# Value projections ahead of the turned keys, fewer warm-up products, shared rows and a later context split in an attention kernel on eight cores

## What was changed

The warm-up products on TensorE go from 14, 6, 10 and 3 to 11, 0, 2 and 0. The first three of four value projections move from between the key maxima to the front, behind the second half of the key projections, and ScalarE moves their results between the roundings of the keys. The last four key tiles are rotated in one pass, and the second rounding of the keys is done in two halves. The load of the exponential's table moves behind the rounding of the queries, the rounding of the tokens behind the gates' exponentials. The form products move ahead in the list, and the first query projection from beat 4 to before the beats. The first maxima product waits for one of four copied queries instead of all. In the groups 0, 2 and 3, no longer in group 0 alone, VectorE copies two of the four rows of maxima and ScalarE the others. In the steps 1 to 6 VectorE makes the output gates ahead of the context's split.

```diff
--- before.py
+++ after.py
@@ -49,9 +49,11 @@
 BEATS = NG * NT
 LEAD = 2
 
-WARM, WARM_MORE = 14, 6
+WARM = 11
 
 ROWS_BEAT = NT - 2
+
+SHARED = (0, 2, 3)
 
 EARLY, LATE, GATE_PACE = 17, 20, 1.15
 
@@ -70,9 +72,9 @@
 
     maxima = [("X", g, t, j) for g in range(NG) for t in range(NQ) for j in range(GH)]
     per = NQ * GH
-    before = [maxima[0], ("I", 0), maxima[1], ("I", 2), maxima[2], ("I", 4), maxima[3], ("I", 6), ("W",), maxima[4],
-              ("K", 1, 0), maxima[5], ("K", 1, 1), maxima[6], maxima[7], ("F", 0), ("rows", 0), maxima[8],
-              maxima[9], ("F", 1)]
+    before = [maxima[0], ("I", 6), maxima[1], ("W",), maxima[2], ("F", 0), maxima[3], ("F", 1), maxima[4],
+              ("K", 1, 0), maxima[5], ("K", 1, 1), maxima[6], maxima[7], ("rows", 0), maxima[8], ("Q", 0),
+              maxima[9]]
     rest = maxima[per + LEAD:]
     beside = [rest[b:b + 1] for b in range(BEATS)]
     items = second_layer_order(0)
@@ -86,13 +88,13 @@
         beside[LATE + n * left // len(late)].append(item)
     for g in range(NG - 1):
         beside[(g + 1) * NT + 2].insert(0, ("B", g))
-    for b, item in ((0, ("K", 2, 0)), (1, ("K", 2, 1)), (2, ("G", 3)), (4, ("Q", 0)), (5, ("K", 3, 0)), (7, ("Q", 1)), (8, ("K", 3, 1)), (11, ("Q", 2)), (14, ("Q", 3))):
+    for b, item in ((0, ("K", 2, 0)), (1, ("K", 2, 1)), (2, ("G", 3)), (5, ("K", 3, 0)), (7, ("Q", 1)), (8, ("K", 3, 1)), (11, ("Q", 2)), (14, ("Q", 3))):
         beside[b].append(item)
     return before, beside
 
 
 
-FRONT = [("K", 0, 0), ("K", 0, 1)]
+FRONT = [("I", 0), ("I", 2), ("I", 4), ("K", 0, 0), ("K", 0, 1)]
 
 
 ROUNDS = {3: (0, 0), 7: (0, 1), 21: (1, 0), 23: (1, 1)}
@@ -522,9 +524,9 @@
         find_roots(0)
         find_roots(1)
         move_tokens(0)
-        act.activation(primed[:, :], eps_s[:, :], ACT.Exp)
         move_tokens(1)
         round_queries()
+        act.activation(primed[:, :], eps_s[:, :], ACT.Exp)
 
         def round_tokens(part):
 
@@ -538,8 +540,13 @@
 
             ts = slice(c * NT // 2, (c + 1) * NT // 2)
             act.wait_ge(k_rotated, c + 1)
-            k = turn_a[:, ts, :].rearrange("p t (h a e) -> p (t h) a e", a=1, e=HD1).broadcast_to([P, NT // 2 * NH1, 2, HD1])
-            act.activation(both_high(ks, ts, 0), k, ACT.Copy).then_inc(k_hi_made, 1)
+            k = turn_a[:, ts, :].rearrange("p t (h a e) -> p (t h) a e", a=1, e=HD1)
+            high = both_high(ks, ts, 0)
+            if c == 0:
+                act.activation(high, k.broadcast_to([P, NT // 2 * NH1, 2, HD1]), ACT.Copy).then_inc(k_hi_made, 2)
+            else:
+                for a in range(2):
+                    act.activation(high[:, :, a:a + 1, :], k, ACT.Copy).then_inc(k_hi_made, 1)
 
         def move_keys(g, k):
             act.activation(k_t[:, g, k * HALF:(k + 1) * HALF], drain(("K", g, k)), ACT.Copy).then_inc(st_freed, 1)
@@ -555,12 +562,13 @@
             act.activation(q_f[:, hs, :].rearrange("p h n -> p (h n)"), bank, ACT.Copy)
             act.activation(q_hi[:, hs, :].rearrange("p h n -> p (h n)"), bank, ACT.Copy).then_inc(st_freed, 1)
 
-        for c in range(2):
-            round_keys(c)
-            if c == 0:
-                round_tokens(0)
+        round_keys(0)
+        move_projected(0)
+        round_keys(1)
+        move_projected(2)
         for k in range(2):
             move_keys(0, k)
+        move_projected(4)
 
         def find_chances():
 
@@ -597,7 +605,7 @@
         def put_rows(g):
 
             bank = drain(("rows", g))
-            for j in range(GH if g else GH // 2):
+            for j in range(GH // 2 if g in SHARED else GH):
                 ins = act.activation(q_t[j * SLOT:j * SLOT + 1, g, j, :], bank[j * SLOT:j * SLOT + 1, 0:QS], ACT.Copy)
             ins.then_inc(st_freed, 1)
 
@@ -646,6 +654,8 @@
             beside([item])
             if item == ("I", NT - 2):
                 find_chances()
+            if item == ("I", NT - 2):
+                round_tokens(0)
             if item == ("K", 1, 1):
                 round_tokens(1)
             if item[0] == "rows":
@@ -726,6 +736,9 @@
 
             n = ST_AT[key]
             wait(pe, st_freed, n - SINGLES + 1)
+            for k, g in enumerate(SHARED):
+                if g and n == ST_AT["rows", g] + SINGLES:
+                    pe.wait_ge(rows_shared, k + 1)
             return st_at(n)
 
         def keep_warm(count, place=pv):
@@ -752,7 +765,6 @@
         pe.wait_ge(bias_put, 2)
         put_bias(keys_at[0][:, 0:HALF], NQ, QRY + P)
         put_bias(keys_at[0][:, HALF:WIDE], NT // 2 - NQ, QRY)
-        keep_warm(WARM_MORE)
         pe.wait_ge(ident_made, 1)
 
         def turn_tokens(k):
@@ -788,7 +800,10 @@
         turn_tokens(1)
         keep_warm(4, tokens_at[0])
         project_keys(1)
-        keep_warm(10)
+        project_values(0)
+        project_values(2)
+        project_values(4)
+        keep_warm(2)
 
         def turn_queries(g, bank):
 
@@ -800,7 +815,7 @@
         def turn_keys(g, k):
             if g == 0:
 
-                pe.wait_ge(k_hi_made, k + 1)
+                pe.wait_ge(k_hi_made, 2 * k + 2)
                 pe.wait_ge(k_lo_made, k + 1)
             bank = fill(("K", g, k))
             for c in range(NT // 2):
@@ -835,14 +850,13 @@
             ins.then_inc(st_filled, 1)
 
         turn_keys(0, 0)
-        keep_warm(3, st_at(2))
         turn_keys(0, 1)
 
         def room(n):
 
             wait(pe, d_freed, n - PAIRS + 1)
             if n == 0:
-                pe.wait_ge(k_read, NT // 2)
+                pe.wait_ge(k_read, 3)
             return d_at(n)
 
         def product(bank, l_hi, l_lo, r_hi, r_lo):
@@ -861,6 +875,8 @@
                 else:
                     pe.wait_ge(q_spread_wide, 1)
                 pe.wait_ge(st_freed, ST_AT["K", g, 1] + 1)
+            if (g, t, j) == (0, 0, 1):
+                pe.wait_ge(q_spread_first, GH)
             bank = room(D_AT["X", g, t, j])
             for k in range(2):
                 cols = slice(k * HALF, (k + 1) * HALF)
@@ -1055,8 +1071,8 @@
             if t == 0:
 
                 pe.wait_ge(st_freed, ST_AT["rows", g] + 1)
-                if g == 0:
-                    pe.wait_ge(rows_shared, 1)
+                if g in SHARED:
+                    pe.wait_ge(rows_shared, SHARED.index(g) + 1)
             for k in range(2):
                 bank = fill(("beat", b, k))
                 for c in range(2):
@@ -1144,13 +1160,12 @@
                 return heads(keys_at[0][:, 0:HALF].rearrange("p (t n) -> p t n", t=2)[:, :, KEY:KEY + P])
             if t < NT // 2:
                 return heads(keys_at[0][:, HALF:HALF + 2 * P].rearrange("p (t n) -> p t n", t=2))
-            at = (t - NT // 2) * P
-            return heads(keys_at[1][:, at:at + 2 * P].rearrange("p (t n) -> p t n", t=2))
+            return heads(keys_at[1].rearrange("p (t n) -> p t n", t=NT // 2))
 
         def turn_keys(t):
 
             dve.wait_ge(keys_projected, min(t // 2, 2) + 1)
-            ts = slice(t, t + 2)
+            ts = slice(t, t + 2 if t < NT // 2 else NT)
             turn(projected(t), heads(turn_a[:, ts, :]), heads(turn_b[:, ts, :]), ts).then_inc(k_read, 1)
 
         qa, qb = heads(q_turned[:, 0, :].rearrange("p (t n) -> p t n", n=P)), heads(q_turned[:, 1, :].rearrange("p (t n) -> p t n", n=P))
@@ -1161,13 +1176,13 @@
 
         def add_turned(c):
             ts = slice(c * NT // 2, (c + 1) * NT // 2)
-            dve.wait_ge(k_read, (c + 1) * NT // 4)
+            dve.wait_ge(k_read, c + 2)
             dve.tensor_tensor(turn_a[:, ts, :], turn_a[:, ts, :], turn_b[:, ts, :], ALU.add).then_inc(k_rotated, 1)
 
         def split_keys(c):
 
             ts = slice(c * NT // 2, (c + 1) * NT // 2)
-            dve.wait_ge(k_hi_made, c + 1)
+            dve.wait_ge(k_hi_made, c + 2)
             dve.tensor_tensor(ks[:, ts, :, 1 + 2 * HD1:1 + 3 * HD1].bitcast(F32R), heads(turn_a[:, ts, :]),
                               ks[:, ts, :, 1:1 + HD1], ALU.subtract).then_inc(k_lo_made, 1)
 
@@ -1179,7 +1194,6 @@
         dve.tensor_tensor(qs[:, :, :, 1:1 + HD1].bitcast(F32R), qa, qs[:, :, :, 1 + HD1:1 + 2 * HD1],
                           ALU.subtract).then_inc(q_lo_made, 1)
         turn_keys(4)
-        turn_keys(6)
         add_turned(1)
         for c in range(2):
             split_keys(c)
@@ -1188,8 +1202,7 @@
         dve.wait_ge(q_turned_first, 1)
         for j in range(GH):
             rows = slice(j * SLOT, (j + 1) * SLOT)
-            ins = dve.tensor_copy(q_t[rows, 0, j, :], tokens_at[0][rows, 0:QS])
-        ins.then_inc(q_spread_first, 1)
+            dve.tensor_copy(q_t[rows, 0, j, :], tokens_at[0][rows, 0:QS]).then_inc(q_spread_first, 1)
 
         def cube(a):
             return a.rearrange("p (c e) -> p c e", e=E2)
@@ -1387,12 +1400,12 @@
                     work[item[0]](*item[1:])
 
 
-        def share_rows():
-            n = ST_AT["rows", 0]
+        def share_rows(g):
+            n = ST_AT["rows", g]
             dve.wait_ge(st_filled, n + 1)
```

(10 more changed lines are left out.)

## The program it belongs to

```python
x = L0_attn_x
xn = _layernorm(x, axis=-1)
x = x + _L0_attn_ref(xn, ...) + _L0_ffn_ref(xn, ...)

# _L0_attn_ref: 16 heads of 8 channels
q = q * cos + rotate_half(q) * sin
k = k * cos + rotate_half(k) * sin
scores = jnp.einsum('bhqd,bhkd->bhqk', q, k) / np.sqrt(HD).astype(np.float32)
attn = jax.nn.softmax(scores, axis=-1)
out = jnp.einsum('bhqk,bhkd->bhqd', attn, v)

# _L0_ffn_ref: 8 heads of 128 channels, 8 experts, the two best weighted by gates
gate_v = _get_sel_gate(x, sel_v_w, rs)
gate_o = _get_sel_gate(x, sel_o_w, rs)
xv = jnp.einsum('bsd,hedp->bshep', x, v_w.reshape(H, E, D, P))
v = jnp.einsum('bshep,bshe->bhsp', xv, gate_v)
att = jax.nn.softmax(jnp.einsum('bhqp,bhkp->bhqk', q, k) * SCALE, axis=-1)
ctx = jnp.einsum('bhqk,bhkp->bqhp', att, v)
weighted = ctx[:, :, :, None, :] * gate_o[..., None]
out = jnp.einsum('bshep,hepd->bsd', weighted, o_w.reshape(H, E, P, D))
```

## Where the time went without the edit

| | before |
|---|---|
| time, median of three runs | 277.0 us |
| profiled execution | 276.89 us |
| its span on the slowest core | 275.1 us |
| TensorE busy (matmul) | 262.3 us, 95% |
| VectorE busy | 215.7 us, 78% |
| GpSimd busy | 164.6 us, 60% |
| ScalarE busy | 159.0 us, 58% |
| TensorE waits for copies of rows into the queries | 0.9 + 0.8 + 0.8 us |
| first key maxima product starts | 22.02 us |
| first beat starts | 34.17 us |

### One profiled run, no edit

The page is one execution under the profiler, slowest core; times in us unless marked ns, Lnnn a source line. Parts: engine busy times, 40 slices in busy tenths (PEclk is TensorE's granted clock), DMA queues, the critical chain, the costliest instruction groups (busy, mean ns, idle before and its releaser), DMA issues.

```text
span 275.1 us, 4600 instructions; the slowest of 8 cores (273.7 to 275.1 us)
## 1 busy us (share of the span) xinstructions
PE 262.3 (95%) x1549; PEld 209.3 (76%) x1549; DVE 215.7 (78%) x621; ACT 159.0 (58%) x392; POOL 164.6 (60%) x118
## 2 busy tenths in 40 slices
PE   8988899898998999999999999999999999999983
PEld 8887676565676667878888878888888888888972
DVE  4798999699673728767987897988788888898576
ACT  2373897967769674834634643653562653555502
POOL 3462910322600850598597597777869859639982
PEclk9999999999999999999999999999999999999998
DMA  6800000020000200401202202012022001300000
GB/s 124 225 27 0 0 2 1 0 79 0 2 0 2 76 1 11 145 17 62 77 4 72 79 2 76 14 64 76 1 79 76 0 1 27 129 0 2 0 0 19
DMA packets 3480, 10.84 MB, mean 39 GB/s; under 512 B 385, under 2 KB 898, under 8 KB 3330
## 3 DMA queue, kind: packets, MB, share of 16 engines
q1 hardware_dynamic: 3312, 10.49, 12.8%
q10 hardware_dynamic: 146, 0.07, 0.1%
HBM read 10.43 MB, written 0.13 MB: 38 GB/s over the span
## 4 chain that ended last, share of the span: by engine, by line
PE 73%; DVE 11%; POOL 8%; ACT 4%; issue 3%; POOLq 0%; ACTq 0%; DVEq 0%
PE psum L850 14%; PE psum L852 14%; PE psum L851 14%; PE psum L976 8%; PE psum L1063 5%; PE psum L1046 5%; DVE max_pad L1254 5%; PE psum L867 4%; PE psum L735 3%; PE psum L916 2%; POOL p_sum L436 2%; POOL wo_lo L393 2%; ACT q_t L601 1%; POOL part L419 1%; PE psum L834 1%
## 5 line engine op out<-in xcount | busy, mean ns | idle before, releaser
L614 ACT ACTIVATE prod<-psum,gates 128x128 f32<-128x128 f32 x192 | 54.8, 371 | 51.1 <-PE psum L852 51.1
L1279 DVE SCALAR_TENSOR_TENSOR v_f<-psum,gates,v_f 128x128 f32<-128x128 f32 x256 | 69.6, 342 | 6.0 <-PE psum L852 6.0
L850 PE MATMUL psum<-wv_hi,x_hi 128*128 128x512 f32 x128 | 56.8, 444 | 0.9 <-ACT q_t L601 0.9
L852 PE MATMUL psum<-wv_lo,x_hi 128*128 128x512 f32 x128 | 50.5, 394 | 0.0
L851 PE MATMUL psum<-wv_hi,x_lo 128*128 128x512 f32 x128 | 50.3, 393 | 0.0
L1254 DVE TENSOR_REDUCE max_pad<-psum 128x1 f32<-128x1024 f32 x32 | 38.2, 1217 | 7.3 <-PE psum L867 7.2
L659 ACT ACTIVATE prob<-psum 128x512 f32<-128x512 f32 x64 | 34.5, 604 | 10.9 <-PE psum L1063 10.6
L1277 DVE TENSOR_SCALAR v_f<-psum,gates 128x128 f32<-128x128 f32 x64 | 19.5, 347 | 26.3 <-PE psum L852 26.2
L419 POOL TENSOR_TENSOR part<-prod 128x768 f32<-128x768 f32 x16 | 29.5, 1843 | 10.4 <-ACT prod L614 10.4
L388 POOL TENSOR_TENSOR wv_lo<-raw_v,wv_hi 128x1024 fp32r<-128x1024 f32 x8 | 19.1, 2393 | 24.6 <-ACT wv_hi L577 15.6
L436 POOL TENSOR_TENSOR p_sum<-prob 128x1024 f32<-128x1024 f32 x8 | 19.1, 2388 | 22.5 <-ACT prob L679 16.9
(11 more groups left out here) (166 smaller groups left out, 491.5 us busy)
## 6 DMA issues: line engine op xcount, KB each, us to landing
raw_v<-in_wv SPq DMA_DIRECT2D x8, 512.0 KB, 3.6
raw_o<-in_wo SPq DMA_DIRECT2D x7, 512.0 KB, 3.4
wqk_s<-in_wqk SPq DMA_DIRECT2D x1, 1024.0 KB, 6.3
x_all<-in_x SPq DMA_DIRECT2D x2, 256.0 KB, 3.9
raw_v<-in_wo SPq DMA_DIRECT2D x1, 512.0 KB, 5.5
w_in_s<-in_w_in SPq DMA_DIRECT2D x1, 256.0 KB, 5.2
out<-acc SPq DMA_DIRECT2D x1, 128.0 KB, 1.7
rest_s<-in_rest_in SPq DMA_DIRECT2D x1, 69.0 KB, 1.9
```

The costliest lines, as they stand in the source:

```text
L614: ins = act.activation(prod[:, t, e, :], bank[:, e * P:(e + 1) * P], ACT.Copy, scale=gates[:, col:col + 1])
L850: pe.matmul(bank, l_hi, r_hi, start=True, stop=False)
L852: return pe.matmul(bank, l_hi, r_lo, start=False, stop=True)
L1279: ins = dve.scalar_tensor_tensor(out=outs[side], in0=src, scalar=g, in1=outs[side], op0=ALU.mult, op1=ALU.add)
```

## A guess before measuring

Behind 100 us TensorE was taken to bound the kernel, so the gain had to come from the first 90 us: 1.3 us at the first rows, 0.9 us query projection, 1.3 us shared rows, 3.5 us; 273.5 us, between 271.8 and 275.6.

## On the chip

Run time went down by 1.3%.

The changed kernel takes 273.45 us (median of four runs, 272.97 to 273.72) against 276.97 us before: ratio 0.9872, 95% interval 0.9858 to 0.9885, 3.5 us less. In the profiled execution the slowest core's span is 271.9 us, before 275.1 us.

A forecast was written before the change was run, and what follows sets the result against it.

The forecast's parts named there:

- the warm-up products ahead of the transposes: Front, TensorE: with fewer of these, transposes are done some 2.5 us sooner; ScalarE's token copy gains 1.5 us.
- The stall of 0.5 us: Key maxima of the front: ScalarE's longer queue was expected to cost 0.5 us, leaving 1.3 us at the first rows.
- the gain at the first rows: First rows of maxima in the front: expected 1.3 us earlier, from maxima beginning about 1.8 us earlier less a 0.5 us stall.
- The 0.4 us that I gave to the merged rotation and the halved rounding: VectorE's key rotation in the front: one merged rotation and a halved rounding save perhaps 0.4 us.
- taking the value projections from between the maxima: Eight key maxima in the front: saves nothing, as VectorE paces them at 1.16 us each.
- one query projection fewer in the beats: Beats: one query projection moves to where a form product stood, saving 0.9 us of TensorE.
- shared rows: Third and fourth groups: sharing halves four ScalarE copies that TensorE waits for, 0.77 us in the third; 1.3 us in all.
- moving the context's split behind the output gates: Behind 100 us: worth nothing that could be seen, as TensorE is busy for 149.97 of 150 us.
- My way to a slower kernel: Front: fewer warm-ups keep TensorE slow through the maxima, outlasting VectorE's 1.16 us; about 278.5 us, chance of slower 0.05.

## Afterwards

### Why the prediction was right in its time and wrong in three of its steps

The forecast was 273.5 us and the kernel takes 273.45 us, 3.5 us under the 276.97 us before. The main cause of the gain is work and waits taken off TensorE's path in three places: about 1.2 us of warm-up products ahead of the first token transposes, 1.2 us in the first beats of the first layer, which lost a query projection, and 1.3 us in the second layer's steps, 1.1 us of it a wait of the weight loads for VectorE's output gates. Shared rows (the copies of a group's key maxima into the queries, divided between two engines) add 0.6 us and the rest of the front 0.2 us. That is some 4.4 us on a core whose clock holds. 1.3 us of it went again, as TensorE's clock fell to half for 3.4 us on some cores; with warm-up products in the idle stretches of the front the kernel took 272.2 us.

- Right: the warm-up products ahead of the transposes stood on the path, and with them gone the copy of the tokens waits for the second root ahead of it on ScalarE. I said 1.5 us, from the slowest core; the mean of the cores is 1.2 us. With these products back, and the idle stretches filled so that no dip of the clock blurs it, the spans of undisturbed cores rose by 1.2 us. The stall of 0.5 us that I expected in the maxima did not come: first maxima product to the first rows took 10.23 us, 10.16 us before. So the gain at the first rows, said to be 1.3 us, was 1.4 us on cores without a dip. The 0.4 us that I gave to the merged rotation and the halved rounding, less what ScalarE's moves cost, came out as 0.23 us from the token copy to the first maxima product; no run undid these two alone.
- Right by the trace: taking the value projections from between the maxima saves nothing by itself, since VectorE paces these (eight in 9.38 us, 9.27 us before). No run put them back.
- Right, with a small miss in size: one query projection fewer in the beats. I said 0.9 us; first beat to the rows of the second group became 1.22 us shorter, and VectorE, nearly full up to 66 us, took nothing of it back: the two groups that follow took as long as before (18.68 and 17.70 us, before 18.68 and 17.69 us). That it is TensorE's product alone is not shown: it took 1.03 us there, and its two copies on ScalarE, 0.60 us each, left these beats with it; no run put it back. Its new place is free because a form product left it: with the second form product put back there alone, undisturbed cores lost 0.65 us.
- Mis-sized: shared rows, said to be 1.3 us for two groups, are worth 0.6 us. In the third group VectorE takes a maximum of 1.2 us first, and TensorE waits 1.12 us for the rows, where it had waited 0.77 us for ScalarE's four copies. The 0.35 us lost there did not reach the next group's rows. In the fourth group the wait fell from 0.87 to 0.30 us. Without sharing in the last two groups the cores without a dip took 270.7 us, with it 270.1 us.
- Wrong: "moving the context's split behind the output gates is worth nothing I can see there" (both are made by VectorE in each step of the second layer, and the gates free a PSUM bank pair that TensorE fills next). It is worth 1.1 us, 0.18 us in each of six steps; with the split put back alone the kernel took 274.46 us, and cores without a dip 271.3 us against 270.1 us. (The steps gained 1.3 us in all; the cause of the other 0.2 us is open.) I had read TensorE's matmul queue, busy for 149.97 of 150 us, as full. Its records stretch over waits: the first value product behind the gates is recorded as 0.50 us while its weights wait 0.35 us for the gates' bank, and as 0.40 us without that. The weight loads, busy for 124.00 of these 150 us, had the gap, and the page before named it: 2.1 us of idle time ahead of weight loads, ended by VectorE's output gates. The Trainium skill says in "Perfetto Trace Analysis", section Identifying the Most-Contended Engine, that matmul busy time is no good measure of the headroom, and names the busy share of the weight loads as one to use instead. This trace agrees, 83% beside 100%; how much of the other 17% can be won, the share does not tell.
- Wrong in kind: the clock. My way to a slower kernel was that too few warm-ups leave TensorE slow through all the maxima, which was all or nothing, and the 273.5 us held no term for the clock. TensorE did not stay slow: on all eight cores the record of the full clock begins between 4.1 and 7.3 us. What came is a dip to 0.50 for 3.4 us, at 21 or 31 us in the profiled execution, and 13 of 32 core spans show the lower mean clock of 0.989 to 0.991 that goes with it. Ahead of the dips TensorE had been busy for 2.3 to 2.7 of 4 us; but five cores with 2.1 to 2.6 us kept their clock. As the time is that of the slowest of eight cores, one dip is enough, and every execution seen had at least two. The dip costs a core 1.3 us. With twelve warm-up products in the idle stretches none of 32 spans dipped. "TensorE: Matmul & The Clock Gate" in the Trainium skill (Part 1: The HAM clock gate) says that the gate lets half or all of the pulses pass, by how busy the array has been; the dips agree with that, 0.50 between stretches of 1.00, and so does the cure, more activity ahead of them.

That the time came out within 0.1 us is luck: 1.3 us unseen in the steps met 1.3 us unseen in the clock, and 0.7 us too much for the shared rows met smaller amounts too little elsewhere. 4.4 less 1.3 us is 3.1 us; most of the rest up to 3.5 us is that the slowest core stood 0.5 us above the mean of its cores before, and after the change 0.2 us above the mean of the dipped ones.

Open: with the early warm-up products back, and the late idle stretches unfilled, only 2 of 32 spans showed a clock of 0.991, though the 1.53 us hole ahead of the first rows was the same. Whether the early products matter themselves or only shift the hole in time, these runs don't tell, nor why one core dips and another with the same filling does not.

### What to carry to other kernels

When work leaves an engine whose clock follows its activity, look at what the stretch that it left is filled with: part of the saved time can be lost again to a slower clock, on some of the cores and so in the slowest (here 1.3 of 4.4 us). Compare stages between cores of one execution before explaining a difference of 1 us. And judge whether TensorE is full by its weight loads and their releasers; a matmul queue at 100% can hide a wait that costs 0.18 us in each step.

### What was not expected of the hardware

- The granted clock fell to 0.50 for 3.4 us, at 31 us on cores 0 and 1 and at 21 us on core 7, while it stayed at 1.00 there on the five others, which ran the same program with no better filling (from 26 to 30 us, 2.48 and 2.29 us busy on cores 0 and 1, and 2.11 to 2.61 us on the five). Putting early warm-up products back made it rarer (2 of 32 spans instead of 13), filling the holes took it away (0 of 32).
- On the second chip, cores 4 to 7 ran at a granted clock of 0.81 for stretches of 4.5 to 6.2 us in the steps, with the two kernels profiled there, and cores 0 to 3 did not: a level beside the 0.50 and 1.00 of the dips. It came in pairs, on cores 6 and 7 four and five times at nearly the same moments, on cores 4 and 5 twice.
